# Row coefficients of a graph layer: degrees by TensorE products with a column of ones, the floor folded into the sum, the reciprocal kept in PSUM

**Profile.** The page is one execution under the profiler, slowest core; times in us unless marked ns, Lnnn a source line. Parts: engine busy times, 40 slices in busy tenths (PEclk is TensorE's granted clock), DMA queues, the critical chain, the costliest instruction groups (busy, mean ns, idle before and its releaser), DMA issues. The chain is left out here.

```text
span 201.6 us, 2822 instructions; the slowest of 8 cores (198.5 to 201.6 us)
## 1 busy us (share of the span) xinstructions
PE 182.2 (90%) x1062; PEld 99.5 (49%) x1062; DVE 154.6 (77%) x287; ACT 62.0 (31%) x103; POOL 91.8 (46%) x113
## 2 busy tenths in 40 slices
PE   5399969999999999999999999989999995997990
PEld 4144414444444499646554655545565652443480
DVE  0270889799782239997999799899989999999443
ACT  0200571862742213131206134051504141315320
POOL 1000794191000000222696486377774978577821
PEclk9999999999999999999999999999999999999997
DMA  6979939920000000000000000008500001001141
GB/s 83 250 291 235 297 112 397 319 102 0 2 3 0 0 0 3 3 0 0 0 0 5 0 0 0 5 0 202 214 0 3 0 0 52 36 16 54 55 155 53
DMA packets 5853, 14.85 MB, mean 74 GB/s; under 512 B 720, under 2 KB 976, under 8 KB 5712
## 3 DMA queue, kind: packets, MB, share of 16 engines
q1 hardware_dynamic: 4976, 12.59, 19.7%
q10 hardware_dynamic: 864, 2.10, 3.7%
HBM read 12.58 MB, written 2.10 MB: 73 GB/s over the span
## 5 line engine op out<-in xcount | busy, mean ns | idle before, releaser
L438 PE MATMUL banks<-zg 128*128 128x128 f16 (+3 forms) x216 | 25.0, 272 | 0.0
L438 PE MATMUL banks<-zl 128*128 128x128 f16 (+3 forms) x216 | 24.9, 272 | 0.0
L514 PE MATMUL banks<-vo,wg 128*128 128x512 f16 (+1 forms) x120 | 21.9, 336 | 1.3 <-issue 1.3
L400 PE MATMUL banks<-wvo,xs 128*128 128x512 f16 x96 | 22.5, 379 | 0.1
L514 PE MATMUL banks<-vo,wl 128*128 128x512 f16 x96 | 22.0, 379 | 0.0
L400 PE MATMUL banks<-xs,wg 128*128 128x512 f16 x96 | 21.0, 379 | 0.0
L538 PE MATMUL banks<-xT,low_l 128*128 128x512 f32 x32 | 17.2, 696 | 4.0 <-DMA xT<-xT 4.0
L438 PEld LDWEIGHTS banks<-zl 128*128 128x128 f16 x216 | 16.3, 98 | 8.1
L438 PEld LDWEIGHTS banks<-zg 128*128 128x128 f16 x216 | 16.4, 98 | 7.2
L1221 POOL TENSOR_TENSOR norm<-sq,half 128x8 f32<-128x8 f32 x1 | 1.7, 1667 | 38.3 <-DVE sq L929 38.3
L514 PEld LDWEIGHTS banks<-vo,wg 128*128 128x128 f16 x120 | 11.7, 98 | 9.4 <-issue 1.8
(11 more groups left out here) (152 smaller groups left out, 327.0 us busy)
## 6 DMA issues: line engine op xcount, KB each, us to landing
mask<-adj SPq DMA_DIRECT2D x1, 4096.0 KB, 24.6
xs<-x SPq DMA_DIRECT2D x1, 2048.0 KB, 10.4
y<-xs SPq DMA_DIRECT2D x7, 256.0 KB, 2.0
xT<-xT ACTq DMA_DIRECT2D x4, 256.0 KB, 9.6
low_l<-WlT SPq DMA_DIRECT2D x4, 256.0 KB, 9.2
xT<-xT ACTq DMA_DIRECT2D x2, 512.0 KB, 10.2
low_l<-Wg_blocks SPq DMA_DIRECT2D x2, 512.0 KB, 5.1
low_l<-Wv SPq DMA_DIRECT2D x2, 512.0 KB, 7.9
```

The lines of the kernel that those rows point to most:

```text
L400: last = nc.tensor.matmul(out, left(a, c), right(b, c), start=(n == 0), stop=(n == len(passes) - 1))
L438: last = nc.tensor.matmul(gram[k][:, place], z[k][:, l, c, tokens], z[k][:, r, c, others], start=(c == 0 and n == 0), stop=(c == DC - 1 an ...
L514: last = nc.tensor.matmul(out, left[:, a, j, :], vo[:, b, j, cols], start=(n == 0), stop=(n == len(passes) - 1))
```

**Timings so far.**

| what | before |
|---|---|
| time, median of 3 | 203.5 us (203.35 to 229.83) |
| the profiled execution | 203.28 us, span of its slowest core 201.6 us |
| TensorE products busy | 182.2 us (90%) |
| VectorE busy | 154.6 us (77%) |
| GpSimd busy | 91.8 us (46%) |
| ScalarE busy | 62.0 us (31%) |
| chain of waits | TensorE 25%, VectorE 19% of the span, followed back to 101 us |
| TensorE busy from 100 to 177 us | 72.3 of 77 us |
| VectorE busy from 100 to 177 us | 72.4 of 77 us |
| the two degree transposes of a row, in the chain | 0.22 us |
| one degree transpose alone | 272 ns, its weight load 140 ns |

**Reference program.**

```python
z_l, z_g, v = h @ W_lang.T, h @ W_grav.T, h @ W_V.T
zn  = z_l / maximum(norm(z_l), EPS)
A_l = maximum(zn @ zn.T, 0) * not_eye * adj
A_g = exp(-maximum(sq + sq.T - 2 * z_g @ z_g.T, 0) / (2 * sigma**2)) * not_eye * adj
K_l = A_l / maximum(A_l.sum(-1), EPS)          # EPS = 1e-8
K_g = A_g / maximum(A_g.sum(-1), EPS)
K   = w_l * K_l + (1 - w_l) * K_g              # w_l = sigmoid(gate_logit)
y   = layernorm(x + (K @ v) @ W_O.T)
```

**Modification.** For each row block the two transposes become two products of the accumulated tile (as the stationary operand) with a column of ones, so that the sum over the lower part arrives in PSUM as one column for each of the two parts. Sum and lower bound are one instruction for each part; for the first part the bound is EPS times the norm, prepared once, in place of a product with the reciprocal norm. The reciprocal is written to PSUM, and the last product reads it there and takes the two gate weights directly.

```diff
-        deg_ps = banks[:, 7, 0:2 * P]
+        deg_ps = banks[:, 7, 0:2]
+        dinv_ps = banks[:, 7, 2:4]
...
                     tile = acc[k][:, i - 1, :] if i > 0 else low_blocks[k][0][:, 0, :]
-                    last = nc.tensor.transpose(deg_ps[:, k * P:(k + 1) * P], tile, ident[:])
+                    last = nc.tensor.matmul(deg_ps[:, k:k + 1], tile, ones[:], start=True, stop=True)
                 last.then_inc(deg_ready, 1)
...
                 dve.wait_ge(deg_ready, i + 1)
-                link(nc.vector.tensor_reduce(low_deg[:, i, :], tiles(deg_ps), AX_X, ALU.add))
-                nc.vector.tensor_scalar(dinv[:, i, L:L + 1], low_deg[:, i, L:L + 1], row_deg[:, i, L:L + 1], rn[:, i:i + 1],
-                                        ALU.add, ALU.mult)
-                link(nc.vector.tensor_scalar(dinv[:, i, G:G + 1], low_deg[:, i, G:G + 1], row_deg[:, i, G:G + 1], None,
-                                             ALU.add))
-                link(nc.vector.tensor_scalar(dinv[:, i, :], dinv[:, i, :], EPS, None, ALU.max))
-                link(nc.vector.reciprocal(dinv[:, i, :], dinv[:, i, :]))
-                nc.vector.tensor_tensor(coef[:, i, :], dinv[:, i, :], weight[:, i, :], ALU.mult).then_inc(coef_ready, 1)
+
+                for k in (L, G):
+                    last = nc.vector.tensor_scalar(total[:, i, k:k + 1], deg_ps[:, k:k + 1], row_deg[:, i, k:k + 1],
+                                                   floor[:, i, k:k + 1], ALU.add, ALU.max)
+                link(last)
+                link(nc.vector.reciprocal(dinv_ps, total[:, i, :]))
+                nc.vector.tensor_tensor(coef[:, i, :], dinv_ps, fixed[:, 0:2], ALU.mult).then_inc(coef_ready, 1)
...
-            nc.vector.tensor_scalar(weight[:, :, L], rn[:], fixed[:, 0:1], None, ALU.mult)
-            nc.vector.tensor_copy(weight[:, :, G], fixed[:, 1:2].broadcast_to([P, NT]))
+            nc.vector.tensor_scalar(floor[:, :, L], norm[:], EPS, None, ALU.mult)
...
             nc.gpsimd.memset(half[:], 0.5)
+            nc.gpsimd.memset(ones[:], 1.0)
+            nc.gpsimd.memset(floor[:], EPS)
```

More of the change, by code:

```diff
@@ L188, in program @@
         mhalf = sb("mhalf", [P, 1])
-        low_deg = sb("low_deg", [P, NT, 2])
         row_deg = sb("row_deg", [P, NT, 2])
-        weight = sb("weight", [P, NT, 2])
-        dinv = sb("dinv", [P, NT, 2])
+        floor = sb("floor", [P, NT, 2])
+        total = sb("total", [P, NT, 2])
+        ones = sb("ones", [P, 1])
         coef = sb("coef", [P, NT, 2])
```

**Predicted.** From 100 to 177 us TensorE was taken as the nearly full engine, with VectorE almost as full. From 203.5 us, 4.2 us of closed waits came off and 0.7 us for degree products was added: 200.0 us, range 197.4 to 203.3 us.

**Outcome.** Run time went down by 1.6%.

| what | before | after |
|---|---|---|
| time, median | 203.43 us (4 runs) | 199.84 us (199.39 to 200.4, 4 runs) |
| ratio after / before | | 0.9844, 95% interval 0.9822 to 0.9866 |
| span of the profiled core | 201.6 us | 198.7 us |
| VectorE busy | 154.6 us | 148.1 us |
| TensorE products busy | 182.2 us | 182.5 us |

The kernel became 1.6% faster (203.4 x (1 - 0.9844) = 3.2 us; by the medians 3.6 us). The 229.83 us of one run of the kernel before belong to a slower state of the chip, and no ratio here uses runs in it. The profiled core is another one after the change (core 5 in place of core 4), but the degree products of row 0 begin at the same place in both traces, 99.9 to 100.0 us, so the 2.9 us between the spans arise behind it.

A forecast was written before the change was run, and what follows sets the result against it.

The forecast's parts named there:

- The step sheds 9 us if reading PSUM ends a wait, 7 us if not: VectorE's coefficient step, eight rows: 1.15 us less a row if reading PSUM ends the last product's waiting, otherwise 0.8 us.
- That wait is for the SBUF side that GpSimd works on: Last product of VectorE's coefficient step: about 0.3 us of its 484 ns average is waiting, probably for GpSimd's SBUF side.
- Most of it doesn't reach the end, because TensorE is the limit: From 100 to 177 us: TensorE's own work is untouched, so the saving can only close its waits, 4.7 us together.
- 4.2 of the 4.7 us of waits are won, mainly in rows 2 and 4 to 7: TensorE's waits, 2.6 us for the formed row and 2.1 us for the coefficients: 4.2 us counted as won.
- each row sheds as much as it waits: Rows 2 and 4 to 7: each row's shedding on VectorE, about 1 us, is as large as TensorE's waits there.
- The degree products give 0.7 us back: On TensorE, two one-column f32 products replace two transposes: up to 0.3 us a pair instead of 0.22 us, 0.7 us back.
- The prediction's way to a slower kernel: On TensorE, one-column products with unhidden loads: 1.0 us a pair, 6.2 us added in eight rows, ending at 205.5 us.

**Why the prediction was right.**

The forecast was 200.0 us, out of 203.5 - 4.2 + 0.7; measured were 199.84 us, a ratio of 0.9844 (0.9822 to 0.9866). The main cause, stated outright: the change shortens VectorE's coefficient step, and in row blocks 4 to 7 TensorE had been standing still behind that step. With the old steps put back in rows 4 to 7 alone the gain vanished (ratio to the kernel before 0.9992, 0.9947 to 1.0036); with the old steps put back in rows 0 to 3 alone nothing was lost (0.985, 0.9819 to 0.9881). The traces say the same on each of the eight cores: from row 0's first degree product to the last product TensorE took 96.2 us before and 93.2 us after, 96.2 us with rows 4 to 7 put back, and 93.2 us with rows 0 to 3 put back.

- **The step sheds 9 us if reading PSUM ends a wait, 7 us if not.** Right. It went from 16.22 to 6.92 us over the eight rows, 9.3 us, and the last product went from 484 ns on the mean to 159 ns in every row. With the reciprocal written to SBUF again 6.7 us were shed.
- **That wait is for the SBUF side that GpSimd works on.** Right. With the reciprocal written to SBUF again the product of row 0 took 1.17 us and ended 0.02 us after the GpSimd instruction that was running, while the reciprocal just before it, which has one input, took its 0.17 us beside that same instruction. In the kernel before, the maximum (169 to 985 ns) and the product (162 to 835 ns) waited, both with nothing but SBUF operands; the reciprocal never did (165 to 167 ns). The Trainium skill's page SBUF — State Buffer (section Who interferes with whom) says that a VectorE instruction with two SBUF inputs contends with a GpSimd instruction that reads SBUF, and that one with at most one SBUF input outside the two-port modes does not. The traces agree for the product: 159 ns with one input in PSUM, up to 1169 ns with both in SBUF. The same section counts `tensor_scalar` among the operations that can enter the two-port modes; the maximum, a `tensor_scalar` from SBUF to SBUF, agrees with it too. Little of the gain hangs on this wait: with the reciprocal in SBUF TensorE took only 0.25 us longer than with the whole change.
- **Most of it doesn't reach the end, because TensorE is the limit.** Right, and shown: the 5.7 us that VectorE sheds in rows 0 to 3 are worth nothing net, and with the step cut to a single instruction of 0.16 us (sum, floor, reciprocal and weights left out) the ratio was 0.9812 (0.9788 to 0.9837), only 0.65 us more was won (1.0 us by the traces), with TensorE busy for all of 147.6 to 176 us.
- **4.2 of the 4.7 us of waits are won, mainly in rows 2 and 4 to 7.** This is the term that was mis-sized. TensorE's waits for VectorE went from 4.68 to 1.71 us, 3.0 us. That each row sheds as much as it waits did not hold either: row 6 waited 1.85 us for its coefficients and its step became 0.60 us shorter. The wait closed because VectorE carries the savings along: it began the step of row 4 no earlier than before (at 148.74 us, before at 148.66 us), but shed 1.56, 0.58 and 0.60 us in rows 4, 5 and 6 and had the coefficients of row 6 done at 166.79 in place of 169.15 us. Row 2 was named wrongly: its wait for the formed row only went from 0.91 to 0.76 us, and it was still 0.8 us with the one-instruction step. The two timelines of row 2 show why (start us, us, engine; DVE is VectorE, POOL is GpSimd, PE is TensorE), the kernel before and then the kernel after:

```profile
130.70 0.53 DVE L1008 TENSOR_TENSOR coef<-dinv,weight 128x2 f32<-128x2 f32 x1
...
131.31 1.55 POOL L1184 TENSOR_TENSOR acc_l<-acc_l,low_l 128x640 f32<-128x640 f32 x1
...
132.15 1.39 DVE L1014 SCALAR_TENSOR_TENSOR a_row<-a_row,coef,e_row 128x640 f32<-128x640 f32 x1
...
133.59 0.66 PE L496 MATMUL banks<-ident,a_row 128*128 128x128 f32 x4 [0.91 <-DVE a_row L1014]
```

The kernel after:

```profile
129.78 0.16 DVE L1008 TENSOR_TENSOR coef<-banks,fixed 128x2 f32<-128x2 f32 x1
...
131.25 1.54 POOL L1185 TENSOR_TENSOR acc_l<-acc_l,low_l 128x640 f32<-128x640 f32 x1
131.31 2.16 DVE L1014 SCALAR_TENSOR_TENSOR a_row<-a_row,coef,e_row 128x640 f32<-128x640 f32 x1
...
133.53 0.66 PE L497 MATMUL banks<-ident,a_row 128*128 128x128 f32 x4 [0.76 <-DVE a_row L1014]
```

After the change `coef` is done at 129.94 us, 1.3 us earlier than before (131.23). But forming the row (L1014) reads two SBUF tensors, and while GpSimd's accumulation of the same row runs it is held up: it ends 0.68 us after that accumulation in both: at 131.31 + 1.55 = 132.86 before and 131.25 + 1.54 = 132.79 after, with the row formed at 133.54 and 133.47 us. The instruction became 0.8 us longer by beginning earlier. The saving was turned into the same kind of wait one instruction further on. The Trainium skill's page SBUF — State Buffer (section SBUF: two separate sides) says that the shared ports are an exclusive lock for the whole instruction of whichever side starts first; these two ends, 0.68 us behind GpSimd's, agree with it. In total VectorE's busy time fell by 6.5 us, not by 9.3. The wait for the formed row of row 6, 0.66 us before and 0.77 us after, stayed in the same way; the kernel after:

```profile
167.87 1.26 POOL L1193 TENSOR_TENSOR xT<-xT,coef_b 128x512 f32<-128x512 f32 x1
...
168.31 0.98 DVE L1014 SCALAR_TENSOR_TENSOR a_row<-a_row,coef,e_row 128x128 f32<-128x128 f32 x1
```

The row is formed at 169.29 us, 0.16 us behind GpSimd's end at 169.13 us. With the step cut to one instruction it began 0.32 us ahead of that GpSimd instruction, took 0.47 us, and the wait was gone.

- **The degree products give 0.7 us back.** Too small. In the chain a row's two products take 0.34 us where the transposes took 0.22 us, 0.12 us a row and 1.0 us in eight rows. Against the kernel with only the transposes and the reduction put back, TensorE is busy 1.15 us more. That such time goes to the end, less what falls into waits, was measured with the products done twice: 2.7 us slower than the change. The prediction's way to a slower kernel, an unhidden 1.0 us a pair, did not occur.
- **What the sum left out.** TensorE's last wait, behind row 7, fell from 1.3 to 1.0 us. And a wait costs more than the idle time recorded for it: TensorE's program is the same in the kernel before and in the one with the transposes put back, but it is busy for 90.2 us in the first and 89.4 us in the second, which has four waits fewer. That makes some 0.2 us a wait, an estimate from these two numbers. Row 4 shows it: from the six products ahead of the row's transposes to the first transpose TensorE took 1.92 us before (151.72 to 153.64) and 1.30 us after (151.94 to 153.24), 0.62 us for a wait recorded with 0.46 us. The kernel after, too, has four waits fewer than the kernel before, which makes 0.8 us.

By the traces the sum is therefore 3.0 + 0.3 + 0.8 - 1.1 = 3.0 us, against 4.2 - 0.7 = 3.5 us forecast and 3.2 us by the ratio. The forecast was as close as it was partly by luck: the waits were put too high and the products too low, and two terms that it did not have made up for most of both.

How the 3.0 us divide between the parts of the change is shown in part. With the transposes and the reduction put back everywhere TensorE's stretch was 0.8 us longer than with the whole change, with the reciprocal in SBUF 0.25 us longer. The larger part, about 1.9 us, comes with what both of these runs kept, the folded floor without a separate maximum, or only with several parts together; which of the two, no run shows. The times alone are too coarse for this: with the transposes and the reduction put back the ratio was 0.9865 (0.9786 to 0.9944), which tells it neither from the whole change nor from half of it.

**What to carry to other kernels.**

When two engines are both nearly full, sum the waits of the one that the end hangs on, row by row: that sum, with what a wait costs beyond its recorded idle time (here some 0.2 us each), and not the time saved on the other engine, is the most that the change can win, and work added to the full engine is subtracted, less what falls into waits that remain. A saving on the other engine can close a wait some rows later, since it is carried along. Then ask of each wait whether the instruction right before it will end earlier when its input comes earlier; a VectorE instruction with two SBUF inputs beside a running GpSimd instruction may only wait longer, unless it now begins ahead of it. Putting a change back in one half of its loop iterations is a cheap way to see where it pays, and the length of the affected stretch on every core of a trace can tell apart what the times can't (here it agreed to 0.1 us over eight cores, while the intervals of the times were up to 3.2 us wide).

**What the runs showed of the hardware.**

- A VectorE product of 128 x 2 elements took 1.17 us in place of 0.16 us while a GpSimd instruction ran that had begun before it, and ended 0.02 us after it.
- A wait of TensorE cost some 0.2 us more than the idle time recorded for it (the estimate above, from 90.2 and 89.4 us of busy time for the same TensorE program with eight and four waits).
- An f32 product of a 128 x 128 tile with one column is recorded as two products with a weight load of 190 to 192 ns each. The pair of tiles of a row takes 0.34 us in the chain, and a second such pair right behind it 0.45 us more. The records of the kernel with the products done twice, line L477 (durations ns min/median/max, first and last start us):

```profile
L477 PEld LDWEIGHTS banks<-ones,acc_l x28: 190/192/192, 114.4 to 172.9; 128*128 128x128 f32 x28
L477 PE MATMUL banks<-ones,acc_l x28: 167/250/250, 114.5 to 173.0; 128*128 128x1 f32 x28
```

In seven rows `acc_l` is multiplied twice a row here, 14 products in all, and 28 are recorded.
